# DVE's patch-closing moves as maxima over an axis of length one, and all transposes in a unit's second part

## The chip, the cores and the metric

One core of one Trainium2 chip runs the kernel. The metric is the device time of one execution in microseconds (us); lower is better. For the kernel before, three runs gave 3581.49, 3583.85 and 3586.32 us, median 3583.85.

## What is computed

The input is `x` of shape (8, 256, 64, 64), in float32. Two layers follow each other, and each adds its result to what it got: `x = x + L0(gn(x))`, then `x = x + L1(gn(x))`, where `gn` is a group normalisation over 32 groups of channels. The first layer, a dynamic 3x3 filter with a projection and a batch normalisation, is not touched by the change. The second is an involution: each image position makes its own 7x7 filter for each of 16 groups of 16 channels.

```python
r = relu(bn(einsum('bchw,oc->bohw', x, w1) + b1))       # 128 features per position
wm = einsum('bchw,oc->bohw', r, w2) + b2                # 16 groups x 49 taps per position
wm = wm.reshape(b, G, 1, K * K, h, w)
xu = _unfold(x, K).reshape(b, G, GC, K * K, h, w)       # 7x7 neighbourhoods of every channel
out = (wm * xu + eps).sum(axis=3)
```

## The kernel before, in words

All arrays and products are float32 or TensorE's fp32r, with splits into a high and a low part where exactness matters. `layer0` and `layer1_features` fill about the first 2150 us. The change is in `layer1_involution`, which takes the rest.

**Units.** The involution's work is cut into 32 units, u = 0 to 31. A unit is one pair of images (`t`, four of them) and one pair of channel groups (`p`, eight of them), so each unit has two groups of 16 channels in two images. Its 128 partitions are group, upper or lower image half, channel and image; partitions 64 to 127 hold the second group. A half has 33 output rows, cut into 11 chunks (`HB`) of three rows. A chunk has 8 blocks of 3x8 positions, and a block reads a patch of 9x14 = 126 numbers (`PATCH`) in each channel. The groups' rows are padded to a pitch of 14, so that a chunk's patch is one stretch of 126 numbers in `xnq` that begins at 42c.

**First part of a unit: the taps.** For each of the 24 positions k of a block, TensorE multiplies the features (`r_hi`, `r_lo`, 352 columns: two images by 176 blocks) by a shifted window of the padded filter weights, in three products into one of four PSUM banks (`taps`, L1364). The result says how much each of the 126 patch numbers counts for position k. DVE takes it out of the bank for the first group (`cols`, L1300) and then ACT for the second (L1218); both write to `cols2`. A bank is free again when ACT has done (`pe.wait_ge(a_act, ...)`), four positions later.

**The transposes.** The patches have to lie along the partitions. TensorE transposes the 126 numbers of each block of a chunk in 8 transposes (`transposes(u, c)`, L1352; "a row of transposes" from here on), in two halves of four, each half into its own bank of `tps`. ACT copies a half out to `xt` (L1208), a ring of four chunks (`RING_T`); half n waits until ACT has copied half n-2. The two groups use the patch with opposite ends: for the second group, the seven numbers past a patch's end have to stand at its beginning. That is the patch-closing move of DVE, `wrap(u, c)` (L1271): on partitions 64 to 127, for all 8 blocks, 7 numbers are moved from 126 numbers further on. The move for chunk c overwrites what the row of transposes c-1 still reads, so `wrap(u, c)` waits for row c-1, and row c waits for `wrap(u, c)` (semaphore `wrapped`). In the kernel before it is a `tensor_copy`.

**Second part: the products.** For chunk c, 32 matrix products (64 instructions in the trace) of the transposed patches with `cols2` give the output rows in one of two banks (`products`, L1377); DVE adds them to the result with two multiply-adds, one operand in PSUM and one in SBUF (`add_products`, L1287 and L1290). TensorE's order in the second part is product row c, transpose row c+3, product row c+1 and so on; the transposes are three rows ahead. DVE's is: add chunk c, closing move for chunk c+4.

**Where the first rows stand.** Three rows of transposes have to be there before the first product. Constants place them in the first part: `T_AT = (18, 21)` puts transpose row 0 after tap position 18 and row 1 after 21 on TensorE; row 2 comes after the last tap. `WRAP_AT = (14, 21)` puts DVE's closing moves 0 and 1 after its columns 14 and 21; moves 2 and 3 come after the last column. `COPY_AT = 20` puts ACT's copies of halves 0 and 1 after its columns 20. ACT's other copies come after its last column, in order, and between them stand four pieces of the next unit's normalisation (`PATCH_AT`).

**The neighbours.** POOL prepares the next unit at the same time: `yq` is scaled (L1133) and added to `xq` (L1138), both in two halves, `normalise` writes the second group's part of `xnq` (L1149; half 0 once transpose row 6 is done, half 1 once all are), and `begin` starts the result (L1158) once the old one is stored. ACT writes the first group's part of `xnq` (L1191). DVE sets the next unit's masks and factors after column 16 (`norm`, L1256 and L1261). SP's queue issues, in program order: the next unit's `x` and `y` in halves, new features if any, `w2`, `b2`, and two stores of the result.

**Loops.** `units` writes unit 0, a loop over units 1 to 6, and an outer loop over the three later pairs of images; its body is the last unit of the pair before (7, 15, 23) and an inner loop over the first seven of the new pair; unit 31 stands alone. In units 7, 15 and 23 the next pair's features are also loaded, and split by ACT (`split`, L1198, between the copies; it waits for the load) and DVE (L1276, between the additions). TensorE has two plain nested loops.

```python
for k in range(POS):
    pe.wait_ge(r_lo_done, t * POS + (k + 1))
    taps(u, k)
    if k in T_AT:
        transposes(u, T_AT.index(k))
for c in range(len(T_AT), RING_T - 1):
    transposes(u, c)
```

Of the kernel before, what the change touches and what calls it, by code (L numbers as in the profile page):

```python
# [6 lines left out]
ALU = mybir.AluOpType  # L7
ACT = mybir.ActivationFunctionType


P = 128
# [16 lines left out]
K1 = 7  # L28
# [5 lines left out]
PATCH = PR * PC  # L34
POS = BR * BC
# [7 lines left out]
HB = NBR // 2  # L43
# [874 lines left out]
def layer1_involution(nc, a, y_dram, r_dram, w2_dram, rows_dram, out, ab, yn):  # L918
# [8 lines left out]
    with ExitStack() as ctx:  # L927
# [6 lines left out]
        RING_T = 4  # L934
# [3 lines left out]
        xt = sb("xt", [PATCH, RING_T, NBC, P])  # L938
# [3 lines left out]
        xnq = sb("xnq", [P, NBC, PITCH])  # L942
# [13 lines left out]
        tps = ctx.enter_context(nc.psum_tensor("tps", [P, 2, N], F32))  # L956
# [4 lines left out]
        TG = 2 * HB  # L961
# [14 lines left out]
        wrapped, y_scaled = sem("wrapped"), sem("y_scaled")  # L976
        t_ready, t_copied = sem("t_ready"), sem("t_copied")
        c_ready, c_first, c_done = sem("c_ready"), sem("c_first"), sem("c_done")
        stored = [sem(f"stored{h}") for h in range(2)]

        NEXT_NORM = 16
        T_AT = (18, 21)
        WRAP_AT = (14, 21)
        COPY_AT = 20
        PATCH_AT = (14, 15, 17, 19)
        AHEAD = 3

# [42 lines left out]
        with nc.Block() as block:  # L1030
# [149 lines left out]
            @block.scalar  # L1180
            def _(act):
                def normalise(u, h, piece):

                    if piece == 0:
                        act.wait_ge(norm_here, u + 1)
                        act.wait_ge(x1_half, 2 * u + (h + 1))

                        positive(act, t_ready, (u - 1) * TG + T_FREE[h])
                    pieces = patch_pieces(0, h)
                    n, to, of = pieces[piece]  # L1190
                    last = act.activation(to, of, ACT.Identity, bias=abu[0:64, n, 1:2], scale=abu[0:64, n, 0:1])  # L1191
                    if piece == len(pieces) - 1:
                        last.then_inc(xn_act, 1)

                def split(t, k):

                    act.wait_ge(r_in[k // PP], t * 32 + 32)
                    act.activation(r_hi[:, k, :, :], r_raw[:, k, :, :], ACT.Identity).then_inc(r_hi_done, 1)  # L1198

                def copy(u, n):  # L1200

                    c, half = n // 2, n % 2

                    act.wait_ge(t_ready, u * TG + (n + 1))
                    if c >= RING_T:

                        act.wait_ge(c_ready, u * HB + (c - RING_T + 1))
                    act.activation(xt[:, c % RING_T, 4 * half:4 * half + 4, :].rearrange("p n c -> p (n c)"),  # L1208
                                   tps[0:PATCH, n % 2, :], ACT.Identity).then_inc(t_copied, 1)

                def unit(t, p, after):
                    u = t * PAIRS + p
                    act.wait_ge(b2_in, u * 48 + 48)
                    positive(act, c_ready, u * HB)
                    for k in range(POS):

                        act.wait_ge(a_dve, u * POS + (k + 1))
                        act.activation(cols2[:, :, :, 1, k // BC, k % BC, :], blocks_of(k % APS), ACT.Identity,  # L1218
                                       bias=b2u[:, 1, k:k + 1], scale=own[:, 1, POS - 1 - k:POS - k]).then_inc(a_act, 1)
                        if k == COPY_AT:  # L1220
                            copy(u, 0)
                            copy(u, 1)
                        if isinstance(u, int) and u == 0 and k + AHEAD < POS:
                            split(0, k + AHEAD)
                    for n in range(2, TG):
                        copy(u, n)
                        if after and n in PATCH_AT:
                            normalise(u + 1, 0, PATCH_AT.index(n))
                        if new_images(after):
                            split(after[0], n - 2)  # L1230
                    if after:
                        for piece in range(4):
                            normalise(u + 1, 1, piece)
                    if new_images(after):
                        for k in range(TG - 2, POS):
                            split(after[0], k)

                act.sem_inc(t_copied, 2)
                act.wait_ge(const_in, 64)
                act.wait_ge(pads, 4)  # L1240
                for h in range(2):
                    for piece in range(4):
                        normalise(0, h, piece)
                for k in range(AHEAD):
                    split(0, k)
                units(act, unit)

            @block.vector
            def _(dve):
# [13 lines left out]
                def wrap(u, c):  # L1263

                    if c > 0:

                        dve.wait_ge(t_ready, u * TG + 2 * c)
                    if c == 0 or BR * (c - 1) + PR <= SPLIT < BR * c + PR:
                        dve.wait_ge(xn_pool, 2 * u + (1 if c == 0 else 2))
                    at = PC * BR * c  # L1270
                    dve.tensor_copy(xnq[64:P, :, at:at + K1], xnq[64:P, :, at + PATCH:at + PATCH + K1]).then_inc(wrapped, 1)  # L1271

                def split(t, k):

# [18 lines left out]
                def unit(t, p, after):  # L1293
                    u = t * PAIRS + p
                    dve.wait_ge(b2_in, u * 48 + 48)
                    positive(dve, c_ready, u * HB)
                    for k in range(POS):

                        dve.wait_ge(a_ready, u * POS + (k + 1))
                        dve.tensor_scalar(cols2[:, :, :, 0, k // BC, k % BC, :], blocks_of(k % APS),  # L1300
                                          own[:, 0, POS - 1 - k:POS - k], b2u[:, 0, k:k + 1], ALU.mult,
                                          ALU.add).then_inc(a_dve, 1)
                        if k == NEXT_NORM and after:
                            norm(*after)
                        if k in WRAP_AT:
                            wrap(u, WRAP_AT.index(k))
                        if isinstance(u, int) and u == 0 and k + AHEAD < POS:
                            split(0, k + AHEAD)
                    for c in range(len(WRAP_AT), RING_T):
                        wrap(u, c)  # L1310
                    k = 0
                    for c in range(HB):
                        add_products(u, c)
                        if c + RING_T < HB:
                            wrap(u, c + RING_T)
                        if new_images(after):
                            upto = POS if c == HB - 1 else 2 * c
                            for k in range(k, upto):
                                split(after[0], k)
                            k = upto  # L1320
# [17 lines left out]
            def _(pe):  # L1338
                def transposes(u, c):

                    if c == 0 or BR * (c - 1) + PR <= SPLIT < BR * c + PR:

                        pe.wait_ge(xn_act, 2 * u + (1 if c == 0 else 2))
                        pe.wait_ge(xn_pool, 2 * u + (1 if c == 0 else 2))

                    pe.wait_ge(wrapped, u * HB + (c + 1))
                    for half in range(2):
                        n = 2 * c + half

                        pe.wait_ge(t_copied, u * TG + (n + 1))  # L1350
                        for m in range(4):
                            last = pe.transpose(tps[0:PATCH, n % 2, P * m:P * m + P],  # L1352
                                                xnq[:, 4 * half + m, PC * BR * c:PC * BR * c + PATCH], ident[:, :])
                        last.then_inc(t_ready, 1)
# [27 lines left out]
                def unit(t, p):  # L1382
                    u = t * PAIRS + p
                    pe.wait_ge(w2_in, u * 16 + 16)
                    for k in range(POS):

                        pe.wait_ge(r_lo_done, t * POS + (k + 1))
                        taps(u, k)
                        if k in T_AT:
                            transposes(u, T_AT.index(k))  # L1390
                    for c in range(len(T_AT), RING_T - 1):
                        transposes(u, c)

                    pe.wait_ge(a_act, u * POS + POS)
                    pe.wait_ge(a_dve, u * POS + POS)
                    for c in range(HB):
                        products(u, c)
                        if c + RING_T - 1 < HB:
                            transposes(u, c + RING_T - 1)
# [59 lines left out]
```

## Time and profile before

| | us |
|---|---|
| median of the runs (lowest, highest) | 3583.85 (3581.49, 3586.32) |
| profiled execution, its own time | 3578.27 |
| its span, from the first to the last instruction | 3576.5 |
| busy: TensorE matmul / weight load | 3116.6 / 2566.8 |
| busy: DVE / ACT / POOL | 2487.3 / 1524.4 / 1766.4 |
| mean granted TensorE clock | 0.942 |

The profile is of one execution. A group is all instructions of one line, engine and operation; its last fields are busy time, the mean length of one in ns, and the engine's idle time just before them with the one that ended it. In the timeline a row is start, length, engine, line, operation, output<-inputs, count, and in brackets the idle time of the engine before it and its releaser; instructions of one kind that follow each other closely are one row, so a row's length covers all of them. Instructions of one engine overlap a little, so a row's length is a little more than the distance to the next start. A granted clock of 1.00 is 2.4 GHz, 0.50 is 1.2 GHz. "issue" is time in which an engine waited for nothing that the profile shows. PEld is TensorE's weight load. In a windows row the fields are the stretch, its length, the busy time and number of instructions of PE, PEld, DVE, ACT and POOL, the mean granted clock, the DMA share and GB/s; a sum row adds up the stretches.

### The profile page before, as it was taken

The page shows a single profiled execution, that of the slowest core. Times are in us where ns is not written, and L with a number is a line of the kernel's source. Part 1 is how long each engine was busy: PE and PEld are TensorE (multiplying, and loading weights), DVE is VectorE, ACT ScalarE, POOL GpSimd, SP SyncE. Part 2 cuts the span into 40 slices and gives each one's busy share as a digit, 9 for nine tenths or more (in the row PEclk, how much of TensorE's full clock was granted, in tenths as well). Part 3 has the DMA queues.
Part 4 walks back from the last instruction along what each step waited for, and adds up shares of the span by engine and source line. Part 5 has one row for each costly group of instructions (what it writes and reads, how often), then busy time and mean ns, then how long its engine had stood idle before and what let it go on. Part 6 is the DMA issues. An engine that isn't in the chain of part 4 may idle for free. (4 is left out here: it accounts for less than half of the span.)

```text
span 3576.5 us, 94615 instructions
## 1 busy us (share of the span) xinstructions
PE 3116.6 (87%) x35984; PEld 2566.8 (72%) x35984; DVE 2487.3 (70%) x4274; ACT 1524.4 (43%) x2549; POOL 1766.4 (49%) x1051
## 2 busy tenths in 40 slices
PE   5999999999999999999947745888788878887888
PEld 4888888888888888888834434777677767676776
DVE  5777777777777777776667724666666676766666
ACT  2121121211212112121125635777777777777776
POOL 3566665556565565656630023445445534544543
PEclk9999999999999999999967766999899989999999
DMA  5002020120201102000058852333333433343332
GB/s 136 18 23 64 21 65 19 30 58 21 65 21 34 50 21 65 21 18 21 18 199 336 341 171 60 79 96 101 103 85 95 115 81 84 86 127 80 80 85 58
DMA packets 132095, 290.92 MB, mean 81 GB/s; under 512 B 28369, under 2 KB 64466, under 8 KB 130770
## 3 DMA queue, kind: packets, MB, share of 16 engines
q1 hardware_dynamic: 112338, 237.76, 23.4%
q10 hardware_dynamic: 18432, 33.56, 2.5%
q0 software_dynamic: 1152, 17.30, 1.1%
q8 instruction: 107, 1.75, 0.2%
q14 instruction: 66, 0.54, 0.1%
HBM read 202.82 MB, written 85.74 MB: 81 GB/s over the span
## 5 line engine op out<-in xcount | busy, mean ns | idle before, releaser
L469 DVE SCALAR_TENSOR_TENSOR prod<-filt,bf,xn 128x512 f32<-128x512 f32 x1024 | 760.8, 748 | 410.1 <-PE filt L531 402.2
L531 PE MATMUL filt<-x_hi,wf_lo 128*128 128x512 f32 x2304 | 907.3, 394 | 0.0
L531 PE MATMUL filt<-x_hi,wf_hi 128*128 128x512 f32 x2304 | 903.7, 392 | 4.1 <-POOL x_lo L227 4.1
L531 PE MATMUL filt<-x_lo,wf_hi 128*128 128x512 f32 x2304 | 901.9, 391 | 0.0
L293 ACT ACTIVATE fu_hi<-fused 128x512 fp32r<-128x512 f32 x128 | 81.0, 633 | 1211.5 <-DVE fused L409 1211.5
L1352 PE MATMUL tps<-ident,xnq 128*126 128x128 f32 x2816 | 413.4, 293 | 180.8 <-DVE xnq L1271 99.5
L1364 PE MATMUL aps<-r_hi,w2u 128*126 128x352 f32 x1536 | 455.5, 364 | 98.8 <-DVE r_lo L1276 60.6
L245 POOL TENSOR_TENSOR sums<-prod 128x1024 f32<-128x1024 f32 x128 | 308.2, 2408 | 470.0 <-DVE prod L469 470.0
L1218 ACT ACTIVATE cols<-aps,b2u,own 126x352 f32<-126x352 f32 x768 | 449.9, 663 | 164.9 <-DVE cols L1300 163.7
L1300 DVE TENSOR_SCALAR cols<-aps,own,b2u 126x352 f32<-126x352 f32 x768 | 442.2, 638 | 101.4 <-PE aps L1364 100.0
L531 PEld LDWEIGHTS filt<-x_lo,wf_hi 128*128 128x128 f32 x2304 | 433.2, 188 | 98.6
L531 PEld LDWEIGHTS filt<-x_hi,wf_hi 128*128 128x128 f32 x2304 | 433.6, 188 | 97.9 <-issue 5.1
L531 PEld LDWEIGHTS filt<-x_hi,wf_lo 128*128 128x128 f32 x2304 | 433.5, 188 | 93.1
L1352 PEld LDWEIGHTS tps<-ident,xnq 128*126 128x126 f32 x2816 | 324.9, 147 | 229.0 <-ACT xt L1208 169.1
L1208 ACT ACTIVATE xt<-tps 126x512 f32<-126x512 f32 x704 | 389.5, 594 | 215.4 <-PE tps L1352 214.7
L242 POOL TENSOR_TENSOR sums<-prod 128x1024 f32<-128x1024 f32 x128 | 308.5, 2410 | 227.6 <-DVE prod L469 227.6
L1364 PEld LDWEIGHTS aps<-r_hi,w2u 128*126 128x126 f32 x1536 | 295.0, 196 | 161.2 <-issue 68.0
L1377 PE MATMUL cps<-cols,xt 126*32 126x48 f32 x22528 | 336.7, 213 | 22.4 <-DVE res L1290 13.5
L1377 PEld LDWEIGHTS cps<-cols,xt 126*32 126x32 f32 x22528 | 290.4, 112 | 80.1 <-issue 76.5
L248 POOL TENSOR_TENSOR sums<-sums 128x1024 f32<-128x1024 f32 x128 | 308.2, 2408 | 10.0
L1287 DVE SCALAR_TENSOR_TENSOR res<-cps,gsel,res 128x192 f32<-128x192 f32 x352 | 146.5, 416 | 182.8 <-PE cps L1377 180.6
L1271 DVE COPY xnq<-xnq 64x56 f32<-64x56 f32 x352 | 172.6, 490 | 139.0 <-PE tps L1352 122.3
(139 smaller groups left out, 3743.5 us busy)
## 6 DMA issues: line engine op xcount, KB each, us to landing
xn<-x SPq DMA_DIRECT2D x32, 1024.0 KB, 12.2
y<-ybuf ACTq DMA_DIRECT2D x128, 256.0 KB, 2.0
ys<-y SPq DMA_DIRECT2D x32, 1024.0 KB, 9.6
xs<-x SPq DMA_DIRECT2D x32, 1024.0 KB, 15.6
r<-rb POOLq DMA_DIRECT2D x8, 2112.0 KB, 11.6
r_lo<-r SPq DMA_DIRECT2D x64, 264.0 KB, 5.1
out<-res SPq DMA_DIRECT2D x128, 120.0 KB
xq<-x SPq DMA_DIRECT2D x64, 168.0 KB, 3.1
```

The source lines that it names most:

```text
L242: pool.tensor_tensor(sums[:, t, 0:2, :], prod[:, t, 0:2, :], prod[:, t, 2:4, :], ALU.add).then_inc(pair_sums, 1)
L245: pool.tensor_tensor(sums[:, t, 2:4, :], prod[:, t, 4:6, :], prod[:, t, 6:8, :], ALU.add).then_inc(pair_sums, 1)
L248: pool.tensor_tensor(sums[:, t, 0:2, :], sums[:, t, 0:2, :], sums[:, t, 2:4, :], ALU.add).then_inc(pool_sums, 1)
L469: dve.scalar_tensor_tensor(prod[:, t, k, :].rearrange("p (h w) -> p h w", w=W), filt[:, (t * K0 + k) % RING, :].rearrange("p (h w) -> p h ...
L531: last = pe.matmul(dst, w(t), v(t), start=(n == 0), stop=(n == len(terms) - 1))
L1208: act.activation(xt[:, c % RING_T, 4 * half:4 * half + 4, :].rearrange("p n c -> p (n c)"), tps[0:PATCH, n % 2, :], ACT.Identity).then_inc ...
L1218: act.activation(cols2[:, :, :, 1, k // BC, k % BC, :], blocks_of(k % APS), ACT.Identity, bias=b2u[:, 1, k:k + 1], scale=own[:, 1, POS - 1 ...
L1271: dve.tensor_copy(xnq[64:P, :, at:at + K1], xnq[64:P, :, at + PATCH:at + PATCH + K1]).then_inc(wrapped, 1)
L1300: dve.tensor_scalar(cols2[:, :, :, 0, k // BC, k % BC, :], blocks_of(k % APS), own[:, 0, POS - 1 - k:POS - k], b2u[:, 0, k:k + 1], ALU.mul ...
L1352: last = pe.transpose(tps[0:PATCH, n % 2, P * m:P * m + P], xnq[:, 4 * half + m, PC * BR * c:PC * BR * c + PATCH], ident[:, :])
L1364: last = pe.matmul(aps[0:PATCH, k % APS, 0:2 * BLK], w2u[:, part, at:at + PATCH], r[:, k, :, :].rearrange("p s n -> p (s n)"), start=(n == ...
L1377: last = pe.matmul(rows_of(c % 2)[PCH * q:PCH * q + PCH, :, :, BC * m:BC * m + BC], xt[:, c % RING_T, m, PCH * q:PCH * q + PCH], cols2[:, ...
```

## The change

In `wrap` the copy becomes a reduction with the operation max over an axis of length one, which gives the same numbers. `T_AT`, `WRAP_AT` and `COPY_AT` go. TensorE makes all taps first, then transpose rows 0, 1 and 2, then the second part as before. DVE makes closing move 0 after column 20 (it was 14) and moves 1 to 3 after its last column. ACT makes all 22 copies after its last column. In units 7, 15 and 23 ACT's feature split number n now comes after copy n (it was after copy n+2), so 22 and no longer 20 of the 24 stand between copies.

```diff
         NEXT_NORM = 16
-        T_AT = (18, 21)
-        WRAP_AT = (14, 21)
-        COPY_AT = 20
+        FIRST_WRAP = 20
         PATCH_AT = (14, 15, 17, 19)
...
-                        if k == COPY_AT:
-                            copy(u, 0)
-                            copy(u, 1)
                         if isinstance(u, int) and u == 0 and k + AHEAD < POS:
                             split(0, k + AHEAD)
-                    for n in range(2, TG):
-                        copy(u, n)
+                    for n in range(TG):
+                        c, half = n // 2, n % 2
+
+                        act.wait_ge(t_ready, u * TG + (n + 1))
+                        if c >= RING_T:
+
+                            act.wait_ge(c_ready, u * HB + (c - RING_T + 1))
+                        act.activation(xt[:, c % RING_T, 4 * half:4 * half + 4, :].rearrange("p n c -> p (n c)"),
+                                       tps[0:PATCH, n % 2, :], ACT.Identity).then_inc(t_copied, 1)
                         if after and n in PATCH_AT:
                             normalise(u + 1, 0, PATCH_AT.index(n))
                         if new_images(after):
-                            split(after[0], n - 2)
+                            split(after[0], n)
...
                     if new_images(after):
-                        for k in range(TG - 2, POS):
+                        for k in range(TG, POS):
                             split(after[0], k)
...
                     at = PC * BR * c
-                    dve.tensor_copy(xnq[64:P, :, at:at + K1], xnq[64:P, :, at + PATCH:at + PATCH + K1]).then_inc(wrapped, 1)
+                    end = xnq[64:P, :, at + PATCH:at + PATCH + K1].rearrange("p m (j o) -> p m j o", o=1)
+                    dve.tensor_reduce(xnq[64:P, :, at:at + K1], end, mybir.AxisListType.X, ALU.max).then_inc(wrapped, 1)
...
-                        if k in WRAP_AT:
-                            wrap(u, WRAP_AT.index(k))
+                        if k == FIRST_WRAP:
+                            wrap(u, 0)
                         if isinstance(u, int) and u == 0 and k + AHEAD < POS:
                             split(0, k + AHEAD)
-                    for c in range(len(WRAP_AT), RING_T):
+                    for c in range(1, RING_T):
                         wrap(u, c)
...
                         taps(u, k)
-                        if k in T_AT:
-                            transposes(u, T_AT.index(k))
-                    for c in range(len(T_AT), RING_T - 1):
+                    for c in range(RING_T - 1):
                         transposes(u, c)
```

ACT's function `copy`, removed by the change, held the lines that now stand in the loop.

## Rows read from the trace of the kernel before

**Rows 1.** The page: chain by line, the closing copy's group; then its line's view (minimum/median/maximum ns).

```profile
PE tps L1352 10%; PE aps L1364 9%; PE cps L1377 6%; DVE xnq L1271 3%; DVE r_lo L1276 1%; DVE cols L1300 1%; ACT xt L1208 1%; DVE res L1287 1%; ACT cols L1218 1%; SPq L1048 1%; SPq L1056 1%; DVE res L1290 0%; DMA r_lo<-r 0%; ACT r_hi L1198 0%; SPq L1080 0%
...
L1271 DVE COPY xnq<-xnq 64x56 f32<-64x56 f32 x352 | 172.6, 490 | 139.0 <-PE tps L1352 122.3
...
L1271 DVE COPY xnq<-xnq x352: 189/193/2581, 2186.4 to 3566.0; 64x56 f32<-64x56 f32 x176
```

**Rows 2.** Windows: sum over four stretches, units 2-6, 10-14, 18-22 and 25-30.

```profile
sum 850.66, PE 729.24 PEld 625.72 DVE 590.75 ACT 653.42 POOL 434.22; mean PE 182.31 PEld 156.43 DVE 147.69 ACT 163.35 POOL 108.55
```

**Rows 3.** Windows: sum over units 1, 9 and 17, one stretch each.

```profile
sum 137.99, PE 115.01 PEld 100.50 DVE 91.37 ACT 92.32 POOL 60.32; mean PE 38.34 PEld 33.50 DVE 30.46 ACT 30.77 POOL 20.11
```

**Rows 4.** Windows: sum of units 8, 16, 24, each from first tap to first product.

```profile
sum 73.12, PE 56.69 PEld 50.08 DVE 53.67 ACT 49.96 POOL 36.15; mean PE 18.90 PEld 16.69 DVE 17.89 ACT 16.65 POOL 12.05
```

**Rows 5.** Windows: sum over units 7, 15 and 23, one stretch each.

```profile
sum 162.92, PE 110.42 PEld 93.15 DVE 122.21 ACT 123.69 POOL 69.80; mean PE 36.81 PEld 31.05 DVE 40.74 ACT 41.23 POOL 23.27
```

**Rows 6.** Windows: unit 12's two parts, unit 31's second; clock is the number after POOL.

```profile
2711.77:2731.41 19.64, 16.15 (x97) 13.62 (x97) 15.11 (x31) 16.93 (x31) 8.65 (x5) 1.00 0.56 154
2731.41:2752.30 20.89, 19.32 (x770) 16.82 (x769) 12.84 (x29) 14.19 (x25) 11.97 (x13) 0.92 0.11 24
3552.57:3570.74 18.17, 17.70 (x769) 15.49 (x768) 9.81 (x28) 9.40 (x18) 0.00 (x0) 1.00 0.12 28
```

**Rows 7.** Timeline of DVE in unit 12.

```profile
2712.55 8.39 DVE L1300 TENSOR_SCALAR cols<-aps,own,b2u 126x352 f32<-126x352 f32 x15 [0.32 <-PE aps L1364]
...
2721.19 1.20 DVE L1300 TENSOR_SCALAR cols<-aps,own,b2u 126x352 f32<-126x352 f32 x2
2722.30 0.16 DVE L1256 TENSOR_TENSOR abu<-ab,msk 128x6 f32<-128x6 f32 x1
...
2722.45 1.20 DVE L1300 TENSOR_SCALAR cols<-aps,own,b2u 126x352 f32<-126x352 f32 x2
...
2727.92 1.19 DVE L1300 TENSOR_SCALAR cols<-aps,own,b2u 126x352 f32<-126x352 f32 x2 [1.77 <-PE aps L1364]
...
2731.52 1.10 DVE L1271 COPY xnq<-xnq 64x56 f32<-64x56 f32 x1 [2.18 <-PE tps L1352]
2732.99 0.42 DVE L1287 SCALAR_TENSOR_TENSOR res<-cps,gsel,res 128x192 f32<-128x192 f32 x1 [0.36 <-PE cps L1377]
...
2734.94 0.82 DVE L1271 COPY xnq<-xnq 64x56 f32<-64x56 f32 x1 [1.08 <-PE tps L1352]
```

**Rows 8.** Timeline of ACT in unit 12.

```profile
2729.70 1.07 ACT L1208 ACTIVATE xt<-tps 126x512 f32<-126x512 f32 x2
```

**Rows 9.** Timeline of TensorE in unit 12, to the next unit's first tap.

```profile
2726.28 1.12 PE L1352 MATMUL tps<-ident,xnq 128*126 128x128 f32 x8 [1.51 <-ACT xt L1208]
...
2730.34 1.14 PE L1352 MATMUL tps<-ident,xnq 128*126 128x128 f32 x8 [1.97 <-ACT xt L1208]
2731.41 1.51 PE L1377 MATMUL cps<-cols,xt 126*32 126x48 f32 x64
2732.85 1.97 PE L1352 MATMUL tps<-ident,xnq 128*126 128x128 f32 x8
...
2752.30 0.42 PE L1364 MATMUL aps<-r_hi,w2u 128*126 128x352 f32 x1 [0.40 <-issue]
```

**Rows 10.** Timeline of POOL in unit 12.

```profile
2726.18 2.65 POOL L1138 TENSOR_TENSOR xq<-xq,yq 128x1152 f32<-128x1152 f32 x1
2730.14 2.43 POOL L1133 TENSOR_TENSOR yq<-yq,ynu 128x1344 f32<-128x1344 f32 x1 [1.31 <-DMA yq<-y]
2732.65 3.06 POOL L1138 TENSOR_TENSOR xq<-xq,yq 128x1344 f32<-128x1344 f32 x1
```

**Rows 11.** Timeline, all engines: end of unit 8, start of unit 9.

```profile
2583.57 0.39 PE L1377 MATMUL cps<-cols,xt 126*32 126x48 f32 x17 [1.77 <-issue]
...
2587.27 0.65 DVE L1300 TENSOR_SCALAR cols<-aps,own,b2u 126x352 f32<-126x352 f32 x1 [0.23 <-PE aps L1364]
```

**Rows 12.** Timeline of ACT in unit 7.

```profile
2504.29 0.50 ACT L1198 ACTIVATE r_hi<-r_lo 128x352 fp32r<-128x352 f32 x1 [1.69 <-DMA r_lo<-r]
```

More of the change, by code:

```diff
@@ L1198, in split @@
                     act.activation(r_hi[:, k, :, :], r_raw[:, k, :, :], ACT.Identity).then_inc(r_hi_done, 1)
[L1200 to L1209, printed above, removed]
                 def unit(t, p, after):
```

## The prediction, made before the changed kernel ran

> **What bounds the kernel now.** I read the page first, from the chain of work that ended last to the groups. The chain names TensorE's transposes, taps and products, and then, with 3% of the span, DVE's patch-closing copy [rows 1]: 3% of 3576.5 is 107 us for an instruction of 64x56 numbers. Its group says what is odd: 352 of them take 490 ns in the mean, while the median of the same 352 is 193 ns and the longest 2581. So 352 x (0.490 - 0.19) = 106 us of its busy time is not work.
>
> Next the windows, cut at each unit's first tap product. The 32 units of the involution, numbered from 0, fall into kinds. Twenty-one ordinary ones (2 to 6, 10 to 14, 18 to 22, 25 to 30) take 850.66 us, 40.51 each [rows 2]. Units 1, 9 and 17 take 137.99, 46.0 each [rows 3]. Units 8, 16 and 24, the first of each later pass of the outer loop, take 73.12 from first tap to first product alone, 24.4 each [rows 4]. Units 7, 15 and 23, which also prepare the next images, take 162.92 [rows 5]. Unit 0 waits for its features, and unit 31 has no unit after it.
>
> Then one ordinary unit in the timeline, number 12, whose first tap stands at 2711.77; below, "at x" is microseconds after a unit's first tap. Its taps and two rows of transposes last until the first product at 19.64 and the rest takes 20.89 at a mean granted clock of 0.92, so that for a part of it TensorE had the lower of its two levels (1.2 and 2.4 GHz). Unit 31 does that second part in 18.17, with POOL silent and the clock at 1.00 [rows 6]. In the second part TensorE is nearly always busy, so what ends there is its own work plus stretched copies. In the first part it is not: the row of transposes after position 21 waits 1.51 us for ACT's copies, holds the last two taps behind it, and the next row waits another 1.97 [rows 9]. DVE feels this as a wait of 1.77 before its last two columns [rows 7].
>
> The stretching is POOL's. The copy for chunk 3 starts at 2731.52 and ends at 2732.62; POOL's multiply started at 2730.14 and ended at 2732.57 [rows 7, 10]. DVE's multiply-add at 2732.99 runs inside POOL's next operation and keeps its 0.42. So the copy waits for POOL and that multiply-add, which has one operand in PSUM, does not.
>
> **The change, part by part.**
>
> *The move as a maximum.* No maximum or reduction stands in the trace. Its lower bound is the copy's 0.19. For the likely value I take DVE's per-element slope between the 6-element multiply at 2722.30, which takes 0.16, and the 192-element multiply-add with 0.42: 0.26/186 = 1.4 ns, so 56 elements give 0.16 + 50 x 0.0014 = 0.23 [rows 7]. The upper bound of an undisturbed one is that 0.42, and of a disturbed one the 1.10 that the copy shows. The copy's 0.19 is below the slope's 0.23, so it moves data faster than its neighbours, and it is also the one that waits for POOL; I take both to be the copy's own, and 0.23 undisturbed for the maximum. By the Trainium skill (SBUF — State Buffer, Who interferes with whom) a reduction on trn2 never contends with GpSimd, while a copy in a two-port mode is blocked for the whole instruction; by that the term stays as it is, and the rival below on the port falls away. By the skill's VectorE: DVE Perf Modes (perf-mode tier table) a reduction has the 1x speed only, which speaks against the change: 56 instead of 28 cycles at 0.96 GHz is an estimated 0.03 more than the copy, 0.22.
>
> *The taps alone.* DVE's columns follow each other by (8.39 - 0.65)/14 = 0.553 (the 0.65 is the length of a single one in unit 9) [rows 7, 11], which ACT and TensorE follow through four banks. Starting at 0.78, position 15 would stand at 9.09; the closing move before it put it at 9.42, so it costs 0.33, and 0.37 as a maximum. It now stands after position 20. The next unit's masks after 16 keep their cost: 2722.45 - 2721.19 = 1.26 for two positions. So position 17 starts at 9.09 + 1.26 = 10.35, position 20 at 12.01, position 21 at 12.01 + 0.55 + 0.37 = 12.93, position 22 at 13.49 and DVE is free at 14.7. Before, position 22 started at 2727.92, at 16.15. TensorE's gap before the two taps is gone.
>
> *The three rows of transposes.* ACT's copies start 2729.70 - 2727.92 = 1.78 after position 22 [rows 7, 8], now at 15.27. Row 0 has been made by then, straight after the last tap. Row 1's closing move runs at about 14.8. A transpose row starts 0.64 after the copy that empties its bank (2729.70 to 2730.34): row 1 at 15.91. Row 2 waits for row 1 to close the next patch: the move began 2731.52 - 2730.34 = 1.18 after the row began; with 0.23 and about 0.1 to start, 1.5 per row: 17.4. The banks are no tighter: ACT empties both in 1.07 [rows 8]. The first product starts 1.07 after row 2: **18.5 in place of 19.64**. What the old order hid under the taps (two rows) is on the path now, and is more than paid by the hole that it made. Queued behind ACT's later copies is only the next unit's normalisation; its half 0 on POOL waits for row 6; with (18.17 - 3)/8 = 1.9 for a product row and a transpose row together, that is about 3 x 1.9 + 2 after the first product, at 26.2, and for POOL's last addition, which ended at 2735.71, at 23.9 [rows 10]. That leaves 2.3 of slack. SP's loads are issued in its own order from the unit's start, and none moves.
>
> *The second part.* Its closing moves no longer wait, so I take unit 31's 18.17 to the end, and 0.40 to the next first tap [rows 6, 9]: 18.5 + 18.17 + 0.40 = 37.1 for an ordinary unit. The granted clock falls in unit 12 after TensorE's two waits of 1.51 and 1.97; the waits that I find now are 1.4 and 0.4, closer together, so I take no fall.
>
> Sum, against the profiled run's own 3578.27 (span 3576.5):
> - 21 ordinary units: 850.66 - 21 x 37.1 = 71.6.
> - Units 1, 9, 17: they start at half clock, where DVE waits 0.23 for each position and they come 0.88 apart [rows 11], 0.33 more; for three to four positions 1.1. 137.99 - 3 x 38.2 = 23.4.
> - Units 8, 16, 24: cold for longer, first product at an assumed 20.0 (18.5 + 1.5): 73.12 - 60.0 = 13.1. Their second part is held by TensorE's own instructions, as the wait on "issue" of 1.77 at its end shows [rows 11], and I give it nothing.
> - Unit 31: only the move, about 1.3. Unit 0: 0.
> - Units 7, 15, 23: ACT now splits the new features after copy 0, not after copy 2, and in unit 7 those land at 2504.29, at 20.3, with ACT idle 1.69 [rows 12]. Copies 1 to 3 stand behind splits of 0.50, so the first product comes about 1.2 later. The stretched moves of the second part give as much back. 0, with 2 either way each.
>
> Together 109.4: 3578.3 - 109.4 = 3468.9. The median of the runs is 5.6 above the profiled one, so **3474**.
>
> **Rivals.**
> *The clock falls in every unit.* TensorE still waits twice between taps and products. The price is in unit 12: transpose row 3 took 1.97 and row 1, at the full clock, 1.12: 0.85 more; the same ratio of 1.76 makes 0.86 of the 1.51 of product row 0, 0.65 less [rows 9]. 1.5 in each of 25 units is 37 us: 3511. For it: the clock falls there now. Against: the waits shrink from 3.5 to 1.8.
> *The tap part keeps its length.* If its hole has another cause than the transposes, copies start at 17.9 as now, row 1 at 18.6, the first product at 21.2, 1.5 later than before instead of 1.1 earlier. 2.6 x 27 = 70 less gain: 3544. Against: both waits before rows 1 and 2 are named as ACT's copies.
> *The maximum waits for POOL too* (or is turned into a copy again, so that the change doesn't do what it says). Then the new place is a trap. In unit 12 POOL is busy at 14.4 to 17.1, 18.4 to 20.8 and 20.9 to 23.9 [rows 10]. Move 1, wanted at 14.8, ends at 17.3; move 2, wanted at 18.6, at 21.0; move 3, wanted at 22.3, at 24.2. Transpose row 3 starts at 24.3 instead of 21.1 (2732.85) and the rest keeps its length: 3.2 less the 0.6 that the copy for chunk 4 now loses (0.82 against 0.19). 2.6 x 21 = 55, and the other kinds, disturbed already, nothing: slower, 3584 + 55 = 3639. It decides where the moves on the path (1, 2, 3 and the later one that meets POOL) average (40.5 - 37.1)/4 = 0.85 above 0.23: from 1.1 us each the gain is gone. For it: no trace row of a reduction. Against: the multiply-add row.
> *Nothing measurable*: gains and new waits cancel within 0.2%, 7 us, which is about what a measurement of this kernel can tell from no change.
>
> **How the numbers follow.** Forecast 0.73, clock 0.09, tap part 0.06, port 0.09, nothing 0.03. All but the last two are faster: 0.88. Range: with the upper 0.42 for the maximum, 0.2 x 3 moves x 27 units = 16 on the clock's 3511 gives 3527, rounded to 3525; below, no cold start in six units (8), 2 each in units 7, 15, 23 and in the second parts of 8, 16, 24 (12) gives 3454, rounded to 3450. It leaves out port, tap part and nothing, 0.18.
>
> **What would show it.** The moves at 0.2 to 0.25 with hardly any spread; DVE's position 22 at 13.5; first product near 18.5; second part near 18.2; ordinary units at 37 to 37.5; TensorE's wait before row 1 about 1.4 for ACT; in units 7, 15, 23 ACT idle before its first split. Wrong if a move lasts 1 us or more, if position 22 still starts near 16, or if the half-clock stretch stands in most units.

## The result

The changed kernel takes 3479.11 us in the median of four runs (3473.9 to 3482.85), against 3583.98 for the kernel before in four. The ratio is 0.9706 with a 95% interval of 0.969 to 0.9723, so it is faster by 2.9%. The profiled execution has a span of 3471.9 us, 104.6 less than before. The forecast was 3474, with a range of 3450 to 3525.

### The profile page after: what moved, and what is told of

The parts are those of the page before. It is cut to its first block and busy times, and to the rows that moved or that the text cites. A ratio compares the mean times of both kernels' runs of the same rounds, so it can differ in the third digit from the quotient of the medians.

```text
span 3471.9 us, 94615 instructions
## 1 busy us (share of the span) xinstructions
PE 3101.1 (89%) x35984; PEld 2540.0 (73%) x35984; DVE 2386.4 (69%) x4274; ACT 1518.0 (44%) x2549; POOL 1765.0 (51%) x1051
## 5 line engine op out<-in xcount | busy, mean ns | idle before, releaser
L1205 ACT ACTIVATE cols<-aps,b2u,own 126x352 f32<-126x352 f32 x768 | 438.9, 664 | 101.2 <-DVE cols L1292 99.5
L1344 PE MATMUL tps<-ident,xnq 128*126 128x128 f32 x2816 | 396.3, 284 | 79.0 <-ACT xt L1216 60.5
L1344 PEld LDWEIGHTS tps<-ident,xnq 128*126 128x126 f32 x2816 | 311.2, 143 | 120.3 <-ACT xt L1216 99.6
L1131 POOL TENSOR_TENSOR yq<-yq,ynu 128x1152 f32<-128x1152 f32 x64 | 145.4, 2272 | 234.8 <-DMA yq<-y 171.6
```

Source lines behind the costliest of these rows:

```text
L1344: last = pe.transpose(tps[0:PATCH, n % 2, P * m:P * m + P], xnq[:, 4 * half + m, PC * BR * c:PC * BR * c + PATCH], ident[:, :])
```

## The profile after

The chain of the work that ended last, by line of the changed kernel. Its lines: 1344 transposes, 1356 taps, 1369 products, 1292 DVE's columns, 1205 ACT's columns, 1216 ACT's copies, 1263 the closing move, 1279 and 1282 DVE's additions, 1268 and 1196 the feature splits, 1131 and 1136 POOL's scaling and addition.

```profile
PE tps L1344 9%; PE cps L1369 8%; DVE cols L1292 7%; PE aps L1356 2%; DVE r_lo L1268 2%; ACT cols L1205 1%; DVE res L1279 1%; ACT xt L1216 1%; SPq L1046 1%; SPq L1054 1%; DVE xnq L1263 0%; DVE res L1282 0%; DMA r_lo<-r 0%; ACT r_hi L1196 0%; SPq L1078 0%
```

The closing move has gone from 3% [rows 1] to 0%, and DVE's columns, 1% before, are 7%: the tap part now runs at the pace of its columns and no longer waits in their midst. The view of the closing move's line (minimum/median/maximum ns) says why:

```profile
L1263 DVE TENSOR_REDUCE xnq<-xnq x352: 207/209/217, 2201.1 to 3461.4; 64x56 f32<-64x56 f32 x176
```

All 352 take 207 to 217 ns. The copy had gone up to 2581 [rows 1]. POOL works as much as before beside them (1765.0 us busy, 1766.4 before). In unit 12, two of its operations:

```profile
2680.70 2.11 POOL L1131 TENSOR_TENSOR yq<-yq,ynu 128x1152 f32<-128x1152 f32 x1 [4.88 <-DMA yq<-y]
2682.89 2.62 POOL L1136 TENSOR_TENSOR xq<-xq,yq 128x1152 f32<-128x1152 f32 x1
```

Moves 0 and 1 start inside them, at 2681.05 and 2683.07 (DVE's timeline below), and take 0.21 each, where moves that waited would have ended with them, at 2682.81 and 2685.51.

The windows, cut at each unit's first tap as before: the sums of the 21 ordinary units [rows 2], of units 1, 9 and 17 [rows 3], of units 8, 16 and 24 to their first product [rows 4], and of units 7, 15 and 23 [rows 5], in this order.

```profile
sum 783.57, PE 728.13 PEld 617.25 DVE 525.39 ACT 649.87 POOL 432.87; mean PE 182.03 PEld 154.31 DVE 131.35 ACT 162.47 POOL 108.22
...
sum 111.25, PE 103.15 PEld 87.45 DVE 74.99 ACT 90.46 POOL 58.22; mean PE 34.38 PEld 29.15 DVE 25.00 ACT 30.15 POOL 19.41
...
sum 61.51, PE 56.18 PEld 48.55 DVE 44.12 ACT 49.67 POOL 29.23; mean PE 18.73 PEld 16.18 DVE 14.71 ACT 16.56 POOL 9.74
...
sum 167.78, PE 112.84 PEld 93.99 DVE 117.79 ACT 123.04 POOL 70.69; mean PE 37.62 PEld 31.33 DVE 39.26 ACT 41.01 POOL 23.56
```

The ordinary unit went from 40.51 to 783.57/21 = 37.3, units 1, 9 and 17 from 46.0 to 37.1, and the first part of units 8, 16 and 24 from 24.4 to 20.5. Units 7, 15 and 23 went the other way, by 4.9 in the sum. Single stretches: the two parts of unit 12 [rows 6], the two parts of unit 6, and units 0 and 31.

```profile
2668.34:2686.80 18.46, 16.69 (x96) 13.65 (x96) 14.73 (x31) 16.83 (x31) 8.14 (x6) 1.00 0.60 164
2686.80:2705.35 18.55, 17.73 (x770) 15.52 (x769) 10.28 (x29) 14.12 (x25) 12.51 (x11) 1.00 0.12 27
2418.18:2437.08 18.90, 17.12 (x96) 13.99 (x96) 14.69 (x31) 17.09 (x31) 8.90 (x7) 0.97 0.60 161
2437.08:2456.66 19.58, 18.74 (x770) 16.48 (x769) 10.31 (x29) 13.99 (x24) 11.78 (x11) 0.94 0.11 25
2151.01:2233.16 82.15, 52.51 (x864) 39.08 (x865) 40.84 (x81) 41.10 (x75) 25.39 (x20) 0.66 0.15 38
3429.56:3466.11 36.55, 34.18 (x864) 29.13 (x864) 24.54 (x57) 26.14 (x48) 3.38 (x4) 1.00 0.13 29
```

Unit 12 has its first product at 18.46 and takes 18.55 from there to the next first tap, at a granted clock of 1.00. That is the length of unit 31's quiet second part in the kernel before, 18.17 and the step of 0.40, though POOL works for 12.51 us in it. Unit 6 is one of four ordinary units (6, 14, 21, 30) that still have a stretch at the lower of TensorE's two levels; it takes 38.5.

The timeline of DVE in unit 12, from the fourth column before the first move on (first tap at 2668.34):

```profile
2678.72 2.30 DVE L1292 TENSOR_SCALAR cols<-aps,own,b2u 126x352 f32<-126x352 f32 x4
2681.05 0.21 DVE L1263 TENSOR_REDUCE xnq<-xnq 64x56 f32<-64x56 f32 x1
2681.30 1.75 DVE L1292 TENSOR_SCALAR cols<-aps,own,b2u 126x352 f32<-126x352 f32 x3
2683.07 0.21 DVE L1263 TENSOR_REDUCE xnq<-xnq 64x56 f32<-64x56 f32 x1
2685.44 0.21 DVE L1263 TENSOR_REDUCE xnq<-xnq 64x56 f32<-64x56 f32 x1 [2.16 <-PE tps L1344]
2686.91 0.21 DVE L1263 TENSOR_REDUCE xnq<-xnq 64x56 f32<-64x56 f32 x1 [1.26 <-PE tps L1344]
```

Of ACT, its last three columns and the first copies:

```profile
2681.97 1.75 ACT L1205 ACTIVATE cols<-aps,b2u,own 126x352 f32<-126x352 f32 x3 [0.25 <-DVE cols L1292]
2683.62 1.07 ACT L1216 ACTIVATE xt<-tps 126x512 f32<-126x512 f32 x2
```

And of TensorE, transpose rows 0, 1 and 2 and the first product row:

```profile
2681.84 1.03 PE L1344 MATMUL tps<-ident,xnq 128*126 128x128 f32 x8
2684.26 1.14 PE L1344 MATMUL tps<-ident,xnq 128*126 128x128 f32 x8 [1.39 <-ACT xt L1216]
2685.78 1.09 PE L1344 MATMUL tps<-ident,xnq 128*126 128x128 f32 x8 [0.38 <-DVE xnq L1263]
2686.80 0.92 PE L1369 MATMUL cps<-cols,xt 126*32 126x48 f32 x64
```

The columns run through to 2683.05. Transpose row 0 is made under them. Row 1 waits 1.39 for ACT's copy at 2683.62, row 2 waits 0.38 for the move at 2685.44, and the first product follows at 2686.80. Against [rows 7 to 9] the two long waits (1.51 and 1.97) have become 1.39 and 0.38, and DVE's wait of 1.77 is gone.

## The experiments

Seven kernels ran, in two groups; ratios are to the kernel before on the same chip in the same group (3576.89 in the first four, 3580.7 in the last three). Comparisons among these kernels go by the lengths of units in the profiles where the times are too close.

**The maximum alone.** The kernel before, its order kept.

```diff
-dve.tensor_copy(xnq[64:P, :, at:at + K1], xnq[64:P, :, at + PATCH:at + PATCH + K1]).then_inc(wrapped, 1)
+end = xnq[64:P, :, at + PATCH:at + PATCH + K1].rearrange("p m (j o) -> p m j o", o=1)
+dve.tensor_reduce(xnq[64:P, :, at:at + K1], end, mybir.AxisListType.X, ALU.max).then_inc(wrapped, 1)
```

> The order of before, only the move as a maximum. If the maximum is what takes POOL's waits away, an ordinary unit is the old first part and the quiet second part, 19.7 + 18.2 + 0.4 = 38.3 in place of 40.5, units 1, 9 and 17 come down to 38 to 39.5 from 46.0, and the time is 3495 to 3520 (the upper end if the granted clock falls in every other unit). Rival, the gain is the order's: within 10 us of 3584.

It took 3517.75 us, ratio 0.9836 (0.9814 to 0.9858). The sum of the 21 ordinary units (windows):

```profile
sum 815.68, PE 724.78 PEld 623.53 DVE 529.00 ACT 652.80 POOL 433.73; mean PE 181.20 PEld 155.88 DVE 132.25 ACT 163.20 POOL 108.43
```

That is 38.84 each. Twelve of them take 38.2, eight take 39.7 with a stretch at the lower granted clock after the first product, and one 39.4. The first theory holds: without any change of the order the maximum brings 1.6%. Units 1, 9 and 17 came down to 40.1 in the mean, where I had expected 38 to 39.5.

**The order alone.** The changed kernel with the copy in the place of the maximum (the diff above, reversed).

> The order of after, with the copy kept. My port mechanism, as worked out in the rival of the prediction: moves 1, 2 and 3 each meet a POOL operation, first product at about 22.2, transpose row 3 at about 24.3, ordinary units at 42 to 43.5, 3620 to 3650, slower than before. Rival, the order alone is worth its 1.1 us a unit whatever the move: about 3550.

It took 3616.63 us, ratio 1.0112 (1.0091 to 1.0133): slower than the kernel before. The ordinary units' sum, then the closing moves and POOL's operations in unit 12 (first tap at 2721.32):

```profile
sum 909.74, PE 779.38 PEld 655.53 DVE 643.74 ACT 654.48 POOL 434.04; mean PE 194.85 PEld 163.88 DVE 160.93 ACT 163.62 POOL 108.51
```

```profile
2734.01 1.74 DVE L1262 COPY xnq<-xnq 64x56 f32<-64x56 f32 x1
...
2737.56 0.90 DVE L1262 COPY xnq<-xnq 64x56 f32<-64x56 f32 x1
2740.76 1.34 DVE L1262 COPY xnq<-xnq 64x56 f32<-64x56 f32 x1 [2.30 <-PE tps L1343]
2744.23 0.98 DVE L1262 COPY xnq<-xnq 64x56 f32<-64x56 f32 x1 [2.13 <-PE tps L1343]
```

```profile
2733.59 2.11 POOL L1131 TENSOR_TENSOR yq<-yq,ynu 128x1152 f32<-128x1152 f32 x1 [4.82 <-DMA yq<-y]
2735.78 2.63 POOL L1136 TENSOR_TENSOR xq<-xq,yq 128x1152 f32<-128x1152 f32 x1
2739.62 2.43 POOL L1131 TENSOR_TENSOR yq<-yq,ynu 128x1344 f32<-128x1344 f32 x1 [1.21 <-DMA yq<-y]
2742.13 3.03 POOL L1136 TENSOR_TENSOR xq<-xq,yq 128x1344 f32<-128x1344 f32 x1
```

That is 43.3 us a unit. Move 0 is wanted at 2734.01 and ends at 2735.75, when POOL's scaling (2733.59 + 2.11) ends; move 1 ends at 2738.46, POOL's addition at 2738.41; move 2 at 2742.10, the next scaling at 2742.05; move 3 at 2745.21, the last addition at 2745.16. All four are held to the end of what POOL does. The holds are not the whole of the 43.3: all 21 ordinary units also have stretches at the lower clock (unit 12's two parts have granted clocks of 0.88 and 0.97), and how much of the time is theirs was not separated. The mechanism is the expected one; the time is just under the 3620 to 3650 that I gave, and the first product of unit 12 comes at 22.80, where I had 22.2. The same order is worth -1.3% with the maximum (0.9706 against 0.9836) and +1.1% with the copy. The two halves of the change are not two gains that add up: the maximum is what makes the order pay.

**The move as a two-operand maximum.** The changed kernel with another instruction that moves the same numbers.

```diff
-end = xnq[64:P, :, at + PATCH:at + PATCH + K1].rearrange("p m (j o) -> p m j o", o=1)
-dve.tensor_reduce(xnq[64:P, :, at:at + K1], end, mybir.AxisListType.X, ALU.max).then_inc(wrapped, 1)
+end = xnq[64:P, :, at + PATCH:at + PATCH + K1]
+dve.tensor_tensor(xnq[64:P, :, at:at + K1], end, end, ALU.max).then_inc(wrapped, 1)
```

> The changed kernel with the move as a two-operand maximum of the seven numbers with themselves, both operands in SBUF. If what makes a DVE instruction wait for POOL is the second SBUF input or the copy's faster mode, and not moving data as such, this one waits too: moves 0 to 3 of an ordinary unit last 0.5 to 2.4 us where POOL works, the first product comes at 22 to 23, and the time is within 10 us of 3617, the kernel with the copy. Rival, only the copy's mode waits: every move at about 0.22 and 3479.

It took 3622.26 us, ratio 1.0121 (1.0104 to 1.0138), like the copy. The view of its line, and in unit 12 its move 0 and POOL's scaling:

```profile
L1263 DVE TENSOR_TENSOR xnq<-xnq x352: 214/218/2351, 2201.3 to 3609.6; 64x56 f32<-64x56 f32 x176
```

```profile
2735.96 1.77 DVE L1263 TENSOR_TENSOR xnq<-xnq 64x56 f32<-64x56 f32 x1
```

```profile
2735.55 2.11 POOL L1131 TENSOR_TENSOR yq<-yq,ynu 128x1152 f32<-128x1152 f32 x1 [4.83 <-DMA yq<-y]
```

Its median, 0.218, is hardly more than the reduction's 0.209, but move 0 ends with POOL's scaling (2735.55 + 2.11 = 2737.66; 2735.96 + 1.77 = 2737.73). So the length of the quiet instruction says nothing of whether it waits: the copy waits, two SBUF operands wait, one SBUF operand in a reduction does not. By the Trainium skill (SBUF — State Buffer, Who interferes with whom) a DVE instruction with two SBUF inputs contends with a GpSimd instruction that reads SBUF, a copy does in its two-port mode, and a reduction on trn2 never; the three kinds agree, with 2351 ns, 2581 ns [rows 1] and 217 ns as the longest of each.

**The splits later.** Two kernels for units 7, 15 and 23. The changed kernel with ACT's split n after copy n+2 as before the change:

```diff
-                            split(after[0], n)
+                            if n >= 2:
+                                split(after[0], n - 2)
...
-                        for k in range(TG, POS):
+                        for k in range(TG - 2, POS):
```

> The changed kernel with ACT's feature split n after copy n+2, as before the change. If the late first product of units 7, 15 and 23 (25.1, 24.9, 24.6 after the first tap) comes from copies that stand behind splits that wait for their load, it goes to about 22 and each of the three units is 2.5 to 3.3 us shorter: 3469 to 3472. Rival, these units are held by DVE's and ACT's split work anyway: the first product moves, the unit's length does not, 3479.

and with 6 in place of 2:

> The same with split n after copy n+6, so that copies 0 to 5 stand behind no split. First theory: first product near 18.5 in units 7, 15 and 23, and with a second part as long as now each is 6 us shorter: about 3461. Rival, the split work holds them: the second part grows by what the first loses and the time stays within 3 us of 3479.

The sums of the three units, the first kernel's and the second's:

```profile
sum 162.54, PE 112.61 PEld 93.67 DVE 117.81 ACT 123.05 POOL 70.56; mean PE 37.54 PEld 31.22 DVE 39.27 ACT 41.02 POOL 23.52
```

```profile
sum 146.57, PE 105.41 PEld 88.31 DVE 119.31 ACT 122.73 POOL 72.96; mean PE 35.14 PEld 29.44 DVE 39.77 ACT 40.91 POOL 24.32
```

With splits two later the three units take 162.54, 5.2 less than the changed kernel's 167.78 and the length of before. The first product of unit 7 comes at 22.85. That is 1.7 a unit, where I had expected 2.5 to 3.3: the first parts are 2.3 a unit shorter, and the second parts got 0.6 longer, so a little of the rival is in it. The time, 3471.39 with a ratio of 0.971 (0.9682 to 0.9737), can't be told from 0.9706, so that it fell into the expected 3469 to 3472 says little; seven of its ordinary units had the low clock, where the changed kernel had four. With splits six later they take 146.57, 7.1 a unit less than in the changed kernel, with first products at 18.4 to 18.7, and the kernel takes 3455.48, ratio 0.9666 (0.9646 to 0.9686). The rival, that the split work holds these units, falls. As the kernel with splits two later is the maximum and the new order with the splits where they were, it also gives the order's worth within one group: 0.971 against 0.9836.

**Copies one column earlier.** The kernel with splits six later, now with ACT's copies 0 and 1 after its column 22 (`copy` is the function of the kernel before).

```diff
+                        if k == 22:
+                            copy(u, 0)
+                            copy(u, 1)
...
-                    for n in range(TG):
+                    for n in range(2, TG):
+                        copy(u, n)
```

> The kernel with splits six later, and ACT's copies of halves 0 and 1 after its column 22 in place of 23. The path to the first product is last columns, copy 0, row 1, move 2, row 2. My sum: copy 0 starts 0.55 earlier, row 1 at 15.4; copy 2 then waits for column 23, so row 2 comes at 17.0 and the first product at 18.0, 0.4 earlier, in 31 units: 12 us below the kernel with splits six later, about 3443. Rival, row 2 is set by DVE's last column and move 1 at 14.9: no gain, within 4 us of 3455.

It took 3431.64 us, ratio 0.9594 (0.9578 to 0.961), the fastest of all; it has the splits six later too. The ordinary units (first stretch and sum), then transpose rows 1 and 2 and the first product row of unit 12 (first tap at 2652.42):

```profile
2265.98:2448.52 182.54, 171.95 (x4320) 145.54 (x4321) 124.97 (x296) 154.28 (x271) 103.55 (x81) 1.00 0.37 97
...
sum 767.32, PE 722.96 PEld 611.29 DVE 525.62 ACT 647.31 POOL 433.56; mean PE 180.74 PEld 152.82 DVE 131.40 ACT 161.83 POOL 108.39
```

```profile
2667.80 1.14 PE L1352 MATMUL tps<-ident,xnq 128*126 128x128 f32 x8 [0.86 <-ACT xt L1206]
...
2669.32 1.14 PE L1352 MATMUL tps<-ident,xnq 128*126 128x128 f32 x8 [0.38 <-ACT xt L1206]
...
2670.40 0.92 PE L1377 MATMUL cps<-cols,xt 126*32 126x48 f32 x64
```

Row 1 starts at 15.38, row 2 at 16.90, the first product at 17.98, as worked out (15.4, 17.0, 18.0). A unit takes 767.32/21 = 36.5, all 21 at a granted clock of 1.00. Most of the rest of the gain over 12 us is that clock: the kernel with splits six later still had low stretches in six of the 21, at 1.5 us each, and a seventh that began in one. TensorE's waits before rows 1 and 2 are 0.86 and 0.38 here, 1.39 and 0.38 in the changed kernel. Whether the shorter wait is what keeps the clock stays open. The changed kernel and the two with later splits have the same waits of 1.4 and 0.38 in every ordinary unit, and four, seven and seven of the 21 units have a low stretch; the kernel with a move in two halves, below, waits longer, 1.47 and 0.44, and has it in three.

**A move in two halves.** The changed kernel, each move as two maxima over four blocks.

```diff
-end = xnq[64:P, :, at + PATCH:at + PATCH + K1].rearrange("p m (j o) -> p m j o", o=1)
-dve.tensor_reduce(xnq[64:P, :, at:at + K1], end, mybir.AxisListType.X, ALU.max).then_inc(wrapped, 1)
+for m in (0, 4):
+    end = xnq[64:P, m:m + 4, at + PATCH:at + PATCH + K1].rearrange("p m (j o) -> p m j o", o=1)
+    last = dve.tensor_reduce(xnq[64:P, m:m + 4, at:at + K1], end, mybir.AxisListType.X, ALU.max)
+last.then_inc(wrapped, 1)
```

> The changed kernel with each closing move made as two maxima over four blocks each. One takes about 0.18, so a move grows by about 0.2. If moves 0 and 2 alone lie on the path (0 in DVE's columns, 2 between rows 1 and 2) and 1 and the later ones have slack, the first product comes 0.35 to 0.45 later and the second part keeps its 18.2: about 3491. Rival, all moves are on the path: 11 x 0.2 = 2.2 us a unit, about 3545.

One move of unit 12:

```profile
2680.76 0.27 DVE L1264 TENSOR_REDUCE xnq<-xnq 64x28 f32<-64x28 f32 x2
```

It took 3478.18 us, ratio 0.9721 (0.9705 to 0.9737): no difference from 0.9706 that can be told, and not the 3491 that I expected. The two halves overlap and take 0.27 together, only 0.06 more than one move, where I had expected 0.2. The first product of most ordinary units comes at 18.58 in place of 18.46, 0.12 later: two moves' worth, which agrees with moves 0 and 2 on the path and 1 off it. The second part of the ordinary units at the full clock takes 18.64 in the mean with the step to the next unit, against 18.57, so the later moves cost 0.07 together and are nearly off the path, not wholly. All eleven on the path would have made 0.7 a unit and 21 us. The effect was too small for the time to decide.

## Why the prediction was right, step by step, and where it was off

- *The maximum undisturbed at 0.23, not waiting for POOL.* Measured 0.209 in the median and 0.217 at most. The estimate worked out from the Trainium skill (VectorE: DVE Perf Modes, the perf-mode tier table), 0.22, was a little nearer.
- *Position 21 at 12.93 and DVE free at 14.7.* It starts at 2681.30, 12.96, and the columns end at 14.71.
- *First product at 18.5.* 18.46 in unit 12. Row 1 at 15.92 (forecast 15.91), row 2 at 17.44 (17.4).
- *Second part like unit 31's.* 18.55 with the step to the next unit (18.17 + 0.40 = 18.57 forecast).
- *No fall of the clock.* Right for 17 of 21 ordinary units at 37.0; four took 38.5, and these 4 x 1.5 = 6.0 are more than the whole of the term's shortfall of 4.5 (850.66 - 783.57 = 67.1 for 71.6); the others were 0.07 shorter than 37.1. The premise behind this step was too narrow: I had read the fall of the kernel before from unit 12 alone, and ten of its 21 ordinary units have none. Unit 20's second part, at a granted clock of 1.00, is as long as unit 12's at 0.92 [rows 6]:

```profile
3085.10:3105.84 20.74, 17.81 (x769) 15.48 (x769) 13.73 (x29) 14.13 (x25) 11.84 (x13) 1.00 0.11 24
```

The eleven units with a fall take 40.6 in the mean and the ten without 40.4. Before the change the fall cost almost nothing, because TensorE at the full clock waited for the held moves in its place: 0.25 and 1.19 before transpose rows 3 and 4 of unit 20, against 0.16 before row 4 of unit 12. Once no move is held, it costs 1.5, in the changed kernel as in the one with the maximum alone (39.7 against 38.2).
- *Units 1, 9, 17.* 137.99 - 111.25 = 26.7 for 23.4. The start at the lower clock that I had taken from unit 9 did not come in this execution: 37.1 like the others. (In the profile of the kernel with earlier copies, units 9 and 17 have it, and take 37.7 against 36.5.) The prediction names only the clock as what sets these units apart, and that is the smaller part of their 46.0. In unit 9 of the kernel before the closing moves 1 and 2 already met POOL:

```profile
2599.58 2.13 DVE L1271 COPY xnq<-xnq 64x56 f32<-64x56 f32 x1
...
2606.15 2.25 DVE L1271 COPY xnq<-xnq 64x56 f32<-64x56 f32 x1
```

TensorE waited 3.12 and 3.09 for them. With the maximum alone the first part of unit 9 went from 26.0 to 20.5, against 19.7 of an ordinary unit.
- *Units 8, 16, 24.* First parts 73.12 - 61.51 = 11.6 for 13.1. Their second part got 1.6 longer in the sum, and no run here shows why: the whole units went from 143.84 to 133.80, 10.0 less. The sums of the whole units, before and after:

```profile
sum 143.84, PE 115.25 PEld 100.23 DVE 87.63 ACT 95.00 POOL 61.20; mean PE 38.42 PEld 33.41 DVE 29.21 ACT 31.67 POOL 20.40
```

```profile
sum 133.80, PE 113.20 PEld 96.32 DVE 75.13 ACT 94.97 POOL 61.80; mean PE 37.73 PEld 32.11 DVE 25.04 ACT 31.66 POOL 20.60
```

- *Unit 31 1.3, unit 0 nothing.* The two in the kernel before (windows) against the last two rows of the windows above: 37.97 - 36.55 = 1.4, and 84.53 - 82.15 = 2.4, which I had left out.

```profile
2152.83:2237.36 84.53, 53.30 (x865) 40.40 (x865) 41.62 (x81) 41.17 (x75) 25.44 (x20) 0.64 0.14 37
3532.77:3570.74 37.97, 33.87 (x864) 29.10 (x864) 24.55 (x57) 26.26 (x48) 2.68 (x2) 1.00 0.13 28
```

- *Units 7, 15, 23 at nothing: the term that was mis-sized.* They lost 4.9. I had the first product 1.2 later, at 23.6, and the second part giving it back. ACT and TensorE in unit 7 (first tap at 2456.66):

```profile
2471.90 0.58 ACT L1216 ACTIVATE xt<-tps 126x512 f32<-126x512 f32 x1
2477.38 0.50 ACT L1196 ACTIVATE r_hi<-r_lo 128x352 fp32r<-128x352 f32 x1 [4.90 <-DMA r_lo<-r]
2477.79 0.58 ACT L1216 ACTIVATE xt<-tps 126x512 f32<-126x512 f32 x1
```

```profile
2478.42 1.11 PE L1344 MATMUL tps<-ident,xnq 128*126 128x128 f32 x4 [5.23 <-ACT xt L1216]
2479.91 1.96 PE L1344 MATMUL tps<-ident,xnq 128*126 128x128 f32 x8 [0.38 <-DVE xnq L1263]
2481.80 1.51 PE L1369 MATMUL cps<-cols,xt 126*32 126x48 f32 x64
```

ACT makes copy 0, waits 4.90 for the features' load (1.69 before [rows 12]), has its first split at 20.7 (0.4 later than my sum) and copy 1 at 21.1; TensorE has waited 5.23, and rows 1 and 2 then run at the lower clock (1.96 for a row, 1.11 for half of one), which I had not counted. The first product comes at 25.1 in place of 22.4, and over the three units 2.4 later in the mean, twice the 1.2 that I had. The second parts gave back 0.8 a unit and not 1.2, all of it in unit 15; in units 7 and 23 nothing came back. The two kernels with later splits confirm the cause: with it taken away the same units are 5.2 and 21.2 shorter in the sum.

The terms sum to 67.1 + 26.7 + 10.0 + 1.4 + 2.4 - 4.9 = 102.7; the involution also began 1.8 earlier (2152.83 and 2151.01), together 104.5 of the 104.6 by which the span fell. The forecast of 109.4 was too large in the ordinary units (by 4.5), in units 8, 16 and 24 (3.1) and in units 7, 15 and 23 (4.9), and too small in units 1, 9 and 17 (3.3) and 0 (2.4). So errors of 12.5 and 5.7 cancel in part, the earlier start takes off another 1.8, and that the forecast of 3474 lies within 5 us of the 3479 measured is to that extent luck.

Of the rivals, *the clock* came true in four units of 21 and cost the 1.5 each that it was priced at. *The tap part keeps its length* fell. *The maximum waits for POOL* fell too, and its consequence was run with the copy in the maximum's place: slower, as worked out, by 1.1% (some 40 us) where the rival had 55. Its ordinary units grew by 909.74 - 850.66 = 59 for the 55 forecast. That this is so near is partly luck, as move 0, which I had not set against POOL's first scaling, met it too, and I had left out the clock, which fell in every unit. Units 1, 9 and 17 and 8, 16 and 24, which I had given nothing, became shorter.

## What to carry to other kernels

Look at the spread of an instruction, not at its mean: 193 in the median and 2581 at most is a wait inside the instruction, which no idle time shows. If it ends when POOL ends, change the instruction's kind before its place: the same re-ordering cost 1.1% with the copy and gained 1.3% with the reduction. And count what stands behind every wait in an in-order queue: three units whose feature splits stood two copies earlier lost 5 us of the gain, and the two fastest kernels of this study have them six copies later. Last, a cost can hide another: the fall of the clock was free while the moves were held, and cost 1.5 us a unit when they no longer were.

## What the runs showed of the hardware beyond what I expected

A maximum over two SBUF operands waits for POOL just as a copy does (2351 ns at most), though it is as quick as the reduction alone. Two half-sized reductions in a row cost 0.27 together and not twice 0.18. And one column's shift of two copies, which took TensorE's longer wait between taps and products from 1.39 to 0.86, came with a full granted clock in all 21 ordinary units, where three to seven of the 21 had a stretch at the lower clock in the four other kernels with the new order and the maximum as a reduction. The number of such units doesn't follow the length of TensorE's waits in these four, so the cause of the fall is not shown.
